# Attention weights normalised before the weighting of values, and local scores from 64 rows of keys each, in a fused attention and feed-forward block

## The chip, the cores and the metric

The kernel runs on one NeuronCore of a Trainium2 chip. The metric is the device time of one execution in microseconds (us). Before the change the median of 3 runs is 220.26 us (219.74 to 220.47).

## The reference, cut to what matters

Input x is 2 sequences of 1024 tokens with 128 features. The block is attention, residual and layer norm, then a gated feed-forward part, residual and layer norm.

```python
# local: 16 heads of 8 features, blocks of 32 queries, keys of the block and of the 32 tokens before it
sc  = where((j > i) & (j <= i + 32), Q @ K.T / sqrt(8), -inf)   # 32 queries x 64 keys, 32 of them allowed
local = softmax(sc) @ V
# latent: 8 heads of 8 features, keys and values are means over chunks of 16 tokens, 64 latents, causal by chunk
rem = (softmax(where(n <= s // 16, GQ @ GK.T / sqrt(8), -inf)) @ GV) @ r_out_w
gl  = sigmoid(sum(Q * gate_local_w))        # one number per token and head
gr  = sigmoid(sum(Q * gate_remote_w))
x = layernorm(x + (gl * local + gr * rem) @ w_out)
# feed-forward, hidden width 512: silu(xW1) * (xW2), gelu(hH1), gelu(hH2), W3
x = layernorm(x + ffn(x))
```

## The kernel before

The 2048 tokens are 16 **tiles** t of 128 tokens; 4 tiles are a **group** g (512 tokens), 8 tiles a sequence. A tile is 4 blocks of 32 queries. The feed-forward part works on 8 **batches** f of 2 tiles. Each engine has its own list of work items, written out in `ORDER` (lines 174 to 269): `scores.5` in the list "PE" is the call `scores(5)`. An engine works its list strictly in that order and waits on semaphores inside each item. There is no other scheduler, so an item that waits holds up everything behind it on its engine.

Per group: products with x of 512 columns (`proj`, L974) give q, k, v and the latent queries gq. ScalarE spreads q and gq into `qa` and `gqa` (L584, L600), in which the 4 strips a of 32 partitions hold one head group each, with zeros elsewhere. VectorE writes `kc` (L730), 4 copies of k, each masked to one of 4 lanes c of a strip. Two more products, `zl` and `zr` (L968), give the sums for the two gates, and ScalarE takes their tanh (L607); sigmoid(z) is (tanh(z/2) + 1) / 2.

Per tile, attention:

- `scores` (L997) makes one product of 128 rows and 256 moving columns per block of 32 queries: 4 lanes times 64 keys. Two blocks share one of the two banks of `scores_ps`.
- VectorE folds the 64 keys of a row onto the 32 allowed ones (`fold`, L769), takes the row maximum (`max`, L775) and subtracts it (`sub`, L782). ScalarE takes the exponential (`exp`, L614). VectorE transposes 32x32 blocks (`turn`, L796), GpSimd splits the result into the part for the previous block of keys and the part for the current one (`part`, L532).
- `pv` (L1052) weighs v, and 4 products with ones (L1055) give the denominators. The products have 32 output partitions each, a quarter of the array.
- The latent branch has `lscores` (L1017, one product per block, with 32 or 64 latents: the first 4 tiles of a sequence see 32), `lmax` (L788), `lshift` (L1027: PE adds the negative maximum), `lexp` (L621), `lturn` (L804), `lpv` (L1068, with ones for denominators at L1070).
- VectorE takes the reciprocals of the denominators over 128 columns (`recip` L824, `lrecip` L812) and multiplies (`weigh` L830, `lweigh` L818). `rem` (L1082) is the product with r_out_w, `rmt` (L840) its gating. GpSimd gates the local result (`gated`, L542), after one addition per group (`gate`, L522), and adds both (`comb`, L550). `y` (L1089) is the product with w_out, `res` to `eps` (L851 to L866) are residual and statistics, `rstd` and `x1_rows` (L499, L557) normalise on GpSimd, `x1_turn` (L1094) transposes, `x1_hi` and `x1_lo` (L671, L925) split the result into a rounded number and its rest.
- `pv` and `lpv` of all tiles share the bank `pv_ps`; `rem`, `y` and `x1_turn` share the bank `mix_ps`. `scores(t)` waits for `sub(t-1)`, `lscores(t)` for `lexp(t-1)`.

Per batch, feed-forward: four stages of products (L1103, L1107, L1119) with activations on ScalarE (`silu` L644, `gelu` L655, rounding `hi` L633), `mul` on VectorE (L876) and the rest `lo` on GpSimd (L512; batch 7 on VectorE, L884). The feed-forward part can start only once all weights are split and a flag is read (`split`, `check`, `flag`).

ScalarE loads a table whenever the next function is in another table (ACT_TABLE_LOAD).

## Time and profile before

| | |
|---|---|
| median of 3 runs | 220.26 us |
| the profiled execution | 218.24 us |
| its span (first to last instruction) | 216.5 us |
| so outside the span | 1.7 us |
| mean granted TensorE clock | 0.987 |

In rows of grouped instructions the columns are: line, engine, operation, output and inputs, shapes, count; then busy time of the group in us and mean duration of one in ns; then idle time of the engine just before them, with what ended it.
### The profile page before, as it was taken

What the parts mean: (1) busy time and instruction counts of PE and PEld (TensorE: products, weight loads), DVE (VectorE), ACT (ScalarE), POOL (GpSimd) and SP (SyncE); (2) the same over time, 40 slices, a digit from 0 to 9 for tenths busy, and PEclk for the clock granted to TensorE, in tenths of its full rate; (3) what the DMA queues carried; (4) which work ended last, traced back from release to release, by engine and by line L of the source; (5) the groups of instructions that cost most, each with busy time, mean ns of one, the idle gap of its engine ahead of it and who ended that gap; (6) DMA issues with size and microseconds to landing.
All of it is one profiled execution on the core that took longest, in us unless ns stands there. A gap on an engine that the chain in (4) does not pass through costs nothing.

```text
span 216.5 us, 5918 instructions
## 1 busy us (share of the span) xinstructions
PE 196.9 (91%) x2171; PEld 165.2 (76%) x2171; DVE 173.0 (80%) x418; ACT 167.1 (77%) x289; POOL 156.9 (72%) x166
## 2 busy tenths in 40 slices
PE   0879997997999999999999999999999999989960
PEld 0347784756788989878788979789899989979850
DVE  6489999999999888889978978989886669235663
ACT  2474688666799998777498889798898987999550
POOL 7035999867659868973879969679999879873221
PEclk9999999999999999999999999999999999999995
DMA  4880500100001000000000000200001000001001
GB/s 141 340 303 0 148 0 5 32 20 2 3 5 48 5 3 0 3 3 0 3 2 5 3 0 3 76 0 3 5 5 29 3 24 3 3 0 29 25 27 48
DMA packets 6481, 7.32 MB, mean 34 GB/s; under 512 B 688, under 2 KB 5168, under 8 KB 6192
## 3 DMA queue, kind: packets, MB, share of 16 engines
q1 hardware_dynamic: 6448, 6.86, 9.8%
q8 instruction: 23, 0.38, 0.7%
q14 instruction: 10, 0.08, 0.1%
HBM read 5.81 MB, written 1.05 MB: 32 GB/s over the span
## 4 chain that ended last, share of the span: by engine, by line
PE 67%; ACT 10%; DVE 8%; issue 7%; POOL 3%; DMA 2%; POOLq 0%; SPq 0%; DVEq 0%; ACTq 0%
PE ring L1103 16%; PE scores_ps L997 11%; PE ring L1107 10%; PE ring L1119 6%; PE ring L974 5%; PE lscores_ps L1017 5%; ACT gqa L600 3%; PE pv_ps L1052 2%; PE ring L968 2%; ACT qa L584 2%; DMA wp<-proj_w 2%; PE pv_ps L1068 2%; PE mix_ps L1082 2%; PE mix_ps L1089 2%; ACT h_hi L633 1%
## 5 line engine op out<-in xcount | busy, mean ns | idle before, releaser
L512 POOL TENSOR_TENSOR h_lo<-hf,h_hi 128x512 fp32r<-128x512 f32 x42 | 53.8, 1286 | 15.4 <-ACT h_hi L633 15.2
L1103 PE MATMUL ring<-h_hi,w_hi 128*128 128x256 f32 x288 | 49.1, 291 | 1.3 <-ACT h_hi L633 1.3
L532 POOL TENSOR_TENSOR prT<-pT,cst 128x512 f32<-128x512 f32 x32 | 40.7, 1282 | 2.7 <-DVE pT L796 2.6
L1103 PEld LDWEIGHTS ring<-h_hi,w_hi 128*128 128x128 f32 x288 | 39.6, 189 | 3.8 <-issue 1.8
L1107 PE MATMUL ring<-h_lo,w_hi 128*128 128x256 f32 x216 | 37.5, 281 | 0.0
L633 ACT ACTIVATE h_hi<-hf 128x512 fp32r<-128x512 f32 x48 | 30.1, 630 | 3.9 <-DVE hf L876 3.5
L655 ACT ACTIVATE hf<-ring,sc 128x256 f32<-128x256 f32 x64 | 27.5, 472 | 7.2 <-PE ring L1119 6.9
L1107 PEld LDWEIGHTS ring<-h_lo,w_hi 128*128 128x128 f32 x216 | 30.6, 188 | 0.4 <-DVE h_lo L884 0.4
L997 PE MATMUL scores_ps<-kc,qa 128*128 128x256 f32 x128 | 30.6, 382 | 0.0
L499 POOL TENSOR_TENSOR rs<-ve,negh 128x1 f32<-128x1 f32 (+1 forms) x24 | 14.7, 612 | 17.1 <-DVE ve L912 9.9
L997 PEld LDWEIGHTS scores_ps<-kc,qa 128*128 128x128 f32 x128 | 23.2, 191 | 3.3 <-issue 0.7
L974 PE MATMUL ring<-xT,wp 128*128 128x512 f32 x32 | 17.8, 657 | 6.5 <-DMA wp<-proj_w 6.2
L876 DVE SCALAR_TENSOR_TENSOR hf<-ring,sc,silu 128x256 f32<-128x256 f32 x32 | 14.6, 472 | 6.7 <-PE ring L1119 2.3
L505 POOL TENSOR_TENSOR w_lo<-hf,w_hi 128x2048 fp32r<-128x2048 f32 (+2 forms) x4 | 12.7, 3174 | 9.9 <-ACT w_hi L676 9.9
L644 ACT ACTIVATE silu<-ring,sc 128x256 f32<-128x256 f32 x32 | 14.7, 471 | 4.1 <-PE ring L1119 3.6
L1017 PE MATMUL lscores_ps<-gkc,gqa 128*128 128x128 f32 (+1 forms) x128 | 17.5, 280 | 0.0
L1103 PE MATMUL ring<-x_hi,w_hi 128*128 128x256 f32 x64 | 15.0, 315 | 2.4 <-DVE flag L937 1.5
L812 DVE RECIPROCAL rlden<-pv_ps 64x128 f32<-64x128 f32 x16 | 15.3, 959 | 1.2 <-PE pv_ps L1070 0.7
L655 ACT ACT_TABLE_LOAD x12 | 15.4, 1283 | 1.0 <-PE ring L1119 0.8
L824 DVE RECIPROCAL rden<-pv_ps 128x128 f32<-128x128 f32 x16 | 15.2, 949 | 0.7 <-PE pv_ps L1070 0.5
L600 ACT ACTIVATE gqa<-ring 32x512 f32<-32x512 f32 x16 | 9.4, 587 | 8.0 <-PE ring L974 7.7
L1017 PEld LDWEIGHTS lscores_ps<-gkc,gqa 128*128 128x128 f32 x128 | 15.5, 191 | 0.0
(100 smaller groups left out, 454.3 us busy)
## 6 DMA issues: line engine op xcount, KB each, us to landing
hf<-ffn_w SPq DMA_DIRECT2D x2, 1024.0 KB, 8.5
xT<-x_cols SPq DMA_DIRECT2D x4, 256.0 KB, 4.3
xr<-x_rows SPq DMA_DIRECT2D x4, 256.0 KB, 4.0
out<-fin SPq DMA_DIRECT2D x8, 128.0 KB, 1.8
hf<-ffn_w SPq DMA_DIRECT2D x1, 512.0 KB, 6.1
wp<-proj_w SPq DMA_DIRECT2D x1, 320.0 KB, 4.4
cst<-consts SPq DMA_DIRECT2D x1, 290.0 KB, 4.8
hf<-ffn_w SPq DMA_DIRECT2D x1, 256.0 KB, 2.7
```

The lines of the kernel that those rows point to most:

```text
L512: pool.tensor_tensor(h_lo[stage][:, c, x], hf[stage][:, c, x], h_hi[stage][:, c, x].bitcast(F32), ALU.subtract).then_inc(sem(f"lo{stage}_r ...
L532: pool.tensor_tensor(prT[t % 2][:, :, :, h, :].rearrange("p c b q -> p (c b) q"), pT[t % 2][:, :, :, :].rearrange("p c b q -> p (c b) q"), ...
L600: act.activation(gqa[r, :, a, :], bank(("gq", g))[r, :].rearrange("p (b q) -> p b q", q=W), ACT.Copy, scale=QK_SCALE).then_inc(sem("gqa_re ...
L633: act.activation(h_hi[stage][:, c, x], hf[stage][:, c, x], ACT.Copy).then_inc(sem(f"hi{stage}_ready"), 1)
L655: act.activation(hf[stage][:, m, 0:n], bank(use)[:, x:x + n], ACT.Gelu, scale=s_h[stage - 1][:, m:m + 1]).then_inc(sem(f"hidden{stage}_rea ...
L812: dve.reciprocal(rlden[:, :], pv_ps[64:128, 2, :]).then_inc(sem("rlden_ready"), 1)
L824: dve.reciprocal(rden[:, :], pv_ps[:, 1, :]).then_inc(sem("rden_ready"), 1)
L974: mm = pe.matmul(o[:, :], wp[:, w, :], xT[g % 2][:, :], start=True, stop=True)
L997: mm = pe.matmul(scores_ps[:, k, x:x + 256], qa[:, w // W, :, :].rearrange("p a q -> p (a q)"), kc[:, :, w:w + 2 * W], start=(b % 2 == 0 a ...
L1017: mm = pe.matmul(lscores_ps[:, b, :, 0:n], gqa[:, w // W, :, :].rearrange("p a q -> p (a q)"), gkc[(g // GPB) % 2][:, :, 0:n], start=False ...
L1103: pe.matmul(o, w_hi[w][:, c], hi[k], start=(start and k == 0), stop=False, skip_group_check=True)
L1107: pe.matmul(o, w_hi[w][:, c], lo[k], start=False, stop=False, skip_group_check=True)
```

## The change

- **Local scores.** The order of columns in wq, wk and the gate vectors is changed on the host, so that two lanes lie in the upper 64 partitions and two in the lower 64. `qa` is now written on all 128 partitions, scaled by a column that is one strip's mask (L584), and `kc` has 2 copies in place of 4. Each block has two products of 64 rows and 128 moving columns: rows 0 to 63 into bank 0, rows 64 to 127 into bank 1.
- **The gate as a key.** Each block of 32 keys in `kc` gets a 33rd column ahead of it that holds the local gate's vector. The score of a query with it is the gate's sum, and it lies in a column that the fold leaves unused. `th` (ScalarE, 16 numbers per row) takes its tanh from the scores' banks. `zl`, its tanh on 512 columns and `gate` go.
- **Normalised weights.** After the exponential VectorE sums each row (`sum`), takes the reciprocal of 16 numbers (`recip`) and multiplies by tanh + 1 (`fac`); GpSimd multiplies the 128x512 weights by it (`norm`), ahead of `turn`. The latent branch does the same with `lsub` (VectorE, in place of `lshift`), `lexp`, `lsum`, `lrecip`, `lnorm` (GpSimd). The products with ones, `weigh`, `lweigh`, `gated` and both reciprocals over 128 columns go. `remp` on ScalarE copies the latent result, and `comb` on VectorE adds `pv`'s bank and `rmt`.
- **Latent scores.** gq is projected as two halves of alternate blocks (4 instructions of 256 columns); `gqa` holds two blocks in one set of weights, and `lscores` has two products per tile in place of four, each with twice the columns. `lturn` is one instruction in place of two.
- **Banks.** `pv_ps` and `mix_ps` are replaced by two banks `side`, which all of `pv`, `lpv`, `rem`, `y` and `x1_turn` take in turn; each waits for the reader of the use two before it. `scores(t)` waits for `th(t-1)`, `lscores(t)` for `lsub(t-1)`.
- **The lists.** All four lists of `ORDER` are written anew. TensorE begins with q, gq, k; ScalarE with qa, qt, gqa. From the items of tile 15 on (`x1_turn.15`, `x1_hi.15`, `x1_lo.15`, `x1_rows.15`) each list holds what it held before but for one or two items: TensorE has `ffn.6.1.3` and `ffn.4.3.1` ahead of it now.

```diff
+def side_plan():
+    return {use: n for n, use in enumerate(use for use in work_of("PE") if use[0] in ("pv", "lpv", "rem", "y", "x1_turn"))}
...
     "PE": (
-        "proj.gq.0 proj.k.0 proj.q.0 proj.v.0 scores.0 proj.gkv.0 proj.zl.0 lscores.0 scores.1 lshift.0 proj.zr.0 "
...
+        "proj.q.0 proj.gq.0 proj.k.0 proj.v.0 scores.0 proj.gkv.0 lscores.0 proj.zr.0 scores.1 lscores.1 proj.gq.1 "
...
     "Pool": (
-        "comb.6 lo.2.0.0 lo.1.1.1 rstd.6 x1_rows.6 gated.7 lo.2.0.1 comb.7 part.9.0 front.k.3 gate.2 lo.1.2.0 "
...
+        "part.6.0 rstd.4 part.6.1 lo.0.2.0 x1_rows.4 lnorm.7 part.7.0 lo.0.2.1 lo.1.1.0 lo.1.1.1 rstd.5 lnorm.8 "
+        "norm.8 x1_rows.5 part.7.1 lnorm.9 norm.9 part.8.0 part.8.1 part.9.0 part.9.1 rstd.6 lo.1.2.0 lo.2.0.0 "
...
-        pv_ps = ps("pv_ps", [P, 4, 128])
-        mix_ps = ps("mix_ps", [P, 512])
+        side = [ps(f"side{i}", [P, 512]) for i in range(SIDE)]
...
-        kc = sb("kc", [P, NC, W + GN])
+        kc = sb("kc", [P, 2, GN // W + 1, 1 + W])
...
+        def wait_side(pe, use):
+            n = side_of[use] - SIDE
+            if n < 0:
+                return
+            kind, t = side_at[n]
+            reader = {"pv": "comb_ready", "lpv": "remp_ready", "rem": "rmt_ready", "y": "res_ready", "x1_turn": "x1_lo_ready"}[kind]
+            pe.wait_ge(sem(reader), t + 1)
...
+            def normal(t):
+                pool.wait_ge(sem("fac_ready"), t + 1)
+                r = pr[t % 2][:, :, :, :, :].rearrange("p x b y j -> p (x b y) j")
+                pool.tensor_tensor(r, r, fac[:, :].unsqueeze(2).to_broadcast([P, BPT * NC, W]), ALU.mult).then_inc(sem("norm_ready"), 1)
+            def latent_normal(t):
+                n = latents(t)
+                pool.wait_ge(sem("rlden_ready"), t + 1)
+                r = lpr[t % 2][:, :, :, 0:n].rearrange("p b c n -> p (b c) n")
+                pool.tensor_tensor(r, r, rlden[:, :].unsqueeze(2).to_broadcast([P, BPT * LC, n]), ALU.mult).then_inc(sem("lnorm_ready"), 1)
...
+            def gate_local(t):
+                act.wait_ge(sem("sub_ready"), t + 1)
+                if t >= 2:
+                    act.wait_ge(sem("fac_ready"), t - 1)
+                act.activation(th[t % 2][:, :], scores_ps[:, :, :].rearrange("p k (r x) -> p (k r) x", x=2 * W)[:, :, W - 1],
+                               ACT.Tanh, scale=0.5).then_inc(sem("th_ready"), 1)
+            def latent_out(t):
+                act.wait_ge(sem("lpv_done"), t + 1)
+                if t >= 1:
+                    act.wait_ge(sem("rem_mm"), t)
+                act.activation(remp[0:64, :], side_bank(("lpv", t))[0:64, 0:P], ACT.Copy).then_inc(sem("remp_ready"), 1)
...
+            def row_sum(t):
+                dve.wait_ge(sem("exp_ready"), t + 1)
+                if t >= 1:
+                    dve.wait_ge(sem("rden_ready"), t)
+                dve.tensor_reduce(den[:, :], pr[t % 2][:, :, :, :, :].rearrange("p x b y j -> p (x b y) j"), AX.X, ALU.add).then_inc(
+                    sem("den_ready"), 1)
+            def factor(t):
+                dve.wait_ge(sem("rden_ready"), t + 1)
+                dve.wait_ge(sem("th_ready"), t + 1)
+                if t >= 1:
+                    dve.wait_ge(sem("norm_ready"), t)
+                dve.scalar_tensor_tensor(out=fac[:, :], in0=th[t % 2][:, :], scalar=1.0, in1=rden[:, :],
+                                         op0=ALU.add, op1=ALU.mult).then_inc(sem("fac_ready"), 1)
+            def combine(t):
+                dve.wait_ge(sem("pv_done"), t + 1)
+                dve.wait_ge(sem("rmt_ready"), t + 1)
+                if t >= 1:
+                    dve.wait_ge(sem("y_mm"), t)
+                dve.tensor_tensor(comb[:, :], side_bank(("pv", t))[:, 0:P], rmt[:, :], ALU.add).then_inc(sem("comb_ready"), 1)
...
                 for b in range(BPT):
-                    k, x = b // 2, 256 * (b % 2)
-                    w = (i * BPT + b) * W
-                    mm = pe.matmul(scores_ps[:, k, x:x + 256], qa[:, w // W, :, :].rearrange("p a q -> p (a q)"), kc[:, :, w:w + 2 * W],
-                                   start=(b % 2 == 0 and not (first and b == 0)), stop=True, skip_group_check=True)
+                    w = i * BPT + b
+                    for k in range(2):
+                        r = slice(64 * k, 64 * k + 64)
+                        keys = kc[r, :, :, :].rearrange("p c b j -> p c (b j)")[:, :, w * (1 + W) + 2:w * (1 + W) + 2 + 2 * W]
+                        mm = pe.matmul(scores_ps[:, k, 128 * b:128 * b + 128], qa[r, w, :, :].rearrange("p a q -> p (a q)"), keys,
+                                       start=(b == 0 and not first), stop=True, skip_group_check=True)
...
-                for b in range(BPT):
-                    w = (i * BPT + b) * W
-                    mm = pe.matmul(lscores_ps[:, b, :, 0:n], gqa[:, w // W, :, :].rearrange("p a q -> p (a q)"), gkc[(g // GPB) % 2][:, :, 0:n],
+                for k in range(BPT // 2):
+                    w = i * BPT // 2 + k
+                    mm = pe.matmul(lscores_ps[:, 2 * k:2 * k + 2, :, 0:n].rearrange("p b c n -> p (b c) n"),
+                                   gqa[:, w, :, :].rearrange("p a q -> p (a q)"),
+                                   gkc[(g // GPB) % 2][:, :, :, 0:n].rearrange("p h c n -> p (h c) n"),
                                    start=False, stop=True, skip_group_check=True)
...
-                for c in range(NC):
-                    mm = pe.matmul(pv_ps[32 * c:32 * c + 32, 1, :], ones_a, pT[t % 2][:, c, :, :].rearrange("p b q -> p (b q)"),
-                                   start=False, stop=True, skip_group_check=True)
```

## Rows read from the trace of the kernel before

**Rows 1.** The page: busy time of each engine

```profile
PE 196.9 (91%) x2171; PEld 165.2 (76%) x2171; DVE 173.0 (80%) x418; ACT 167.1 (77%) x289; POOL 156.9 (72%) x166
```

**Rows 2.** Busy us of PE, PEld, DVE, ACT, POOL in three stages, then in one stretch

```profile
0.00:66.30 66.30, 54.97 (x561) 40.18 (x562) 59.01 (x120) 43.96 (x71) 44.89 (x46) 1.00 0.24 81
66.30:187.90 121.60, 121.15 (x1458) 106.26 (x1457) 100.11 (x254) 105.52 (x186) 101.01 (x111) 1.00 0.04 10
187.90:216.50 28.60, 20.80 (x156) 18.78 (x154) 13.86 (x45) 17.58 (x35) 11.01 (x12) 0.90 0.09 24
...
140.00:170.00 30.00, 30.00 (x405) 27.92 (x404) 25.75 (x71) 27.68 (x47) 26.70 (x30) 1.00 0.03 7
```

**Rows 3.** Timeline of POOL: x1_rows.3 and x1_rows.15, the stages' bounds

```profile
65.53 0.79 POOL L557 TENSOR_SCALAR x<-xr,mv,rs 128x128 f32<-128x128 f32 x1
...
187.11 0.80 POOL L557 TENSOR_SCALAR x<-xr,mv,rs 128x128 f32<-128x128 f32 x1 [0.18 <-POOL rs L499]
```

**Rows 4.** Timeline of PE (start, us, instructions): latent scores, pv, a stage's products, scores

```profile
16.66 1.08 PE L1017 MATMUL lscores_ps<-gkc,gqa 128*128 128x64 f32 x8
...
62.56 0.64 PE L1103 MATMUL ring<-h_hi,w_hi 128*128 128x256 f32 x4
...
65.75 1.11 PE L1017 MATMUL lscores_ps<-gkc,gqa 128*128 128x128 f32 x8
66.69 1.02 PE L974 MATMUL ring<-xT,wp 128*128 128x512 f32 x2
67.55 0.27 PE L1094 MATMUL mix_ps<-cst,x 128*128 128x128 f32 x1
67.75 0.67 PE L1052 MATMUL pv_ps<-prT,vx 128*32 128x32 f32 x40
68.24 0.41 PE L1055 MATMUL pv_ps<-pT,cst 128*32 128x128 f32 x8
68.46 0.28 PE L1068 MATMUL pv_ps<-lprT,gvx 128*32 128x128 f32 x2
...
68.80 0.28 PE L1070 MATMUL pv_ps<-lprT,cst 128*32 128x128 f32 x2
69.01 0.50 PE L1103 MATMUL ring<-x_hi,w_hi 128*128 128x256 f32 x2
...
71.22 1.89 PE L997 MATMUL scores_ps<-kc,qa 128*128 128x256 f32 x8
72.95 0.38 PE L1089 MATMUL mix_ps<-wo,comb 128*128 128x128 f32 x2
```

**Rows 5.** Groups of POOL by line

```profile
L532 POOL TENSOR_TENSOR prT<-pT,cst 128x512 f32<-128x512 f32 x32 | 40.7, 1282 | 2.7 <-DVE pT L796 2.6
...
L542 POOL TENSOR_TENSOR glo<-gate,loc 128x128 f32<-128x128 f32 x16 | 7.3, 458 | 1.0 <-DVE loc L830 1.0
...
L522 POOL TENSOR_SCALAR gate<-gate 128x512 f32<-128x512 f32 x4 | 6.0, 1500 | 0.0
```

**Rows 6.** Groups of DVE by line

```profile
L812 DVE RECIPROCAL rlden<-pv_ps 64x128 f32<-64x128 f32 x16 | 15.3, 959 | 1.2 <-PE pv_ps L1070 0.7
L824 DVE RECIPROCAL rden<-pv_ps 128x128 f32<-128x128 f32 x16 | 15.2, 949 | 0.7 <-PE pv_ps L1070 0.5
...
L782 DVE TENSOR_TENSOR pr<-scores_ps,mx 128x512 f32<-128x512 f32 x16 | 10.8, 677 | 0.2
L730 DVE TENSOR_TENSOR kc<-ring,cst 128x2048 f32<-128x2048 f32 x4 | 9.1, 2277 | 1.2 <-PE ring L974 1.2
...
L830 DVE TENSOR_TENSOR loc<-pv_ps,rden 128x128 f32<-128x128 f32 x16 | 4.4, 278 | 0.1
...
L788 DVE TENSOR_REDUCE lnmx<-lscores_ps 128x8 fp32r<-128x256 f32 x8 | 3.3, 409 | 0.4 <-PE lscores_ps L1017 0.4
```

**Rows 7.** Groups of ACT by line

```profile
L655 ACT ACT_TABLE_LOAD x12 | 15.4, 1283 | 1.0 <-PE ring L1119 0.8
...
L671 ACT ACTIVATE x_hi<-mix_ps 128x128 fp32r<-128x128 f32 x16 | 4.4, 275 | 2.5 <-PE mix_ps L1094 2.4
```

More of the change, by code:

```diff
@@ L72 @@
 RING = 3
+SIDE = 2
 NEG = -1.0e30
@@ L280, in seq_block @@
     use_at = {n: use for use, n in plan.items()}
+    side_of = side_plan()
+    side_at = {n: use for use, n in side_of.items()}
     with ExitStack() as ctx:
@@ L564, in _ @@
             do = {"front": front, "split": split_w, "lo": split_h, "rstd": first_rstd, "rstd2": second_rstd,
-                  "gate": gate_one, "part": part, "gated": gated_local, "comb": combine, "x1_rows": x1_rows}
+                  "part": part, "norm": normal, "lnorm": latent_normal, "x1_rows": x1_rows}
             for kind, *at in work_of("Pool"):
@@ L686, in _ @@
             act.activation(warm[:, 1:2], warm[:, 0:1], ACT.Exp).then_inc(sem("table_in"), 1)
[L687 removed]
+            do = {"out": out_of, "th": gate_local, "exp": exp, "lexp": latent_exp, "remp": latent_out, "silu": silu_of, "gelu": gelu, "hi": upper, "zs": down_out,
                   "x1_hi": x1_hi_cols, "split": split_w, "check": check_w}
@@ L941, in _ @@
             do = {"pool": pool_x, "out": out_of, "fold": fold, "max": row_max, "sub": subtract, "lmax": latent_max,
-                  "turn": turn, "lturn": latent_turn, "lrecip": latent_reciprocals, "recip": reciprocals,
-                  "lweigh": latent_weigh, "weigh": weigh, "rmt": gated_remote,
+                  "lsub": latent_subtract, "sum": row_sum, "recip": reciprocals, "fac": factor, "lsum": latent_sum,
+                  "lrecip": latent_reciprocals, "turn": turn, "lturn": latent_turn, "rmt": gated_remote, "comb": combine,
                   "res": first_sum, "stats": first_stats, "aggr": first_aggr, "eps": first_eps,
@@ L1184, with pad, by_lane @@
     x = f["L0_attn_x"].reshape(TOK, D)
-    def pad(w):
-        o = np.zeros((D, NA, 32), w.dtype)
-        o[:, :, 0:LC * HD] = w.reshape(D, NA, LC * HD)
+    def pad(w, *halves):
+        o = np.zeros((D, NA, 2, LC * HD), w.dtype)
+        for h in halves:
+            o[:, :, h] = w.reshape(D, NA, LC * HD)
         return o.reshape(D, 128)
+    def by_lane(w):
+        return w.reshape(-1, NA, NC, HD).transpose(0, 2, 1, 3).reshape(w.shape)
     def rows(w, n):
```

282 lines of the change are left out of this document (136 added, 146 removed), and 169 rows, old and new, of the table ORDER.

## The prediction

> **What bounds the kernel now.** I read the busy shares first [rows 1], which name TensorE and leave the other three engines at 72 to 80%. A share is a mean, so I cut the span at two items that both versions have in all lists, x1_rows.3 and x1_rows.15 [rows 3], and read each stage [rows 2]. In the **middle** (66.3 to 187.9 us) TensorE is busy for 121.15 of 121.60 us: it is the bound, and the others have 16 to 21 us of idle time each. In the **start** (0 to 66.3 us) no engine is full; VectorE has most, 59.0 us, of which the first microseconds clear buffers. In the **tail** (28.6 us) only feed-forward work is left. The reader should see that a saving on TensorE is worth its full length in the middle only as long as no other engine fills up.
>
> **TensorE, middle.** Paces are from start to start [rows 4].
>
> - Local scores: 8 instructions in 72.95 - 71.22 = 1.73 us per tile, 0.216 each, for 256 columns. After the change there are 16 instructions of 128 columns. The latent scores give the pace of 128 columns, 8 in 66.69 - 65.75 = 0.94, or 0.112 each after the first. If the upper and the lower 64 rows run side by side, a tile takes 8 x 0.112 = 0.90; if one after the other, 16 x 0.112 = 1.79. No row shows products of 64 rows. The nearest is pv, where four products on different quarters of the output columns run together: 40 instructions in 68.24 - 67.75 = 0.49 us of starts, 0.012 each, against 0.112. I take 0.90 and keep 1.79 for a rival. Saved: 8 tiles x 0.83 = 6.6.
> - The weight loads speak against this. 8 instructions with 64 columns of latent keys take 1.08 us, 8 with 128 columns 1.11 [rows 4]: the pace of 0.112 is not set by the columns alone, so it must be the load of 128x128 weights. Loads of 64 rows would have to overlap too. The Trainium skill (TensorE: Matmul & The Clock Gate, LDWEIGHTS) says that a load's time goes by its columns and not by its rows; by that rule alone the pair would take 1.79 and nothing would be gained, while the same page lets loads of different row groups overlap. The trace has neither case.
> - A change of shape costs something: from the last product of 32 output columns (68.80) to the next full one (69.01) is 0.21 us, where 0.11 is the pace, so about 0.09 per change. By the new list the middle has 56 changes and not 44: 12 x 0.09 = 1.1 lost. The Trainium skill (TensorEngine Tiling (Array Packing), Key Properties) says that changing the mode drains the engine; the 0.09 agrees.
> - Latent scores: with 32 latents 4 instructions in place of 8 at 0.112, saved 0.45 x 4 tiles = 1.8; with 64 latents the 4 have 256 columns at 0.216, the same time. lshift: 9 at about 0.25 (a full product of 256 to 512 columns, between 0.11 and 0.43) = 2.3. Products with ones: 68.46 - 68.24 = 0.22, x 11 = 2.4; those of lpv ran beside the products they go with (two rows within 0.01 us) and give nothing. zl: 67.55 - 66.69 = 0.86, x 2 = 1.7.
> - The new lists move work from the start into the middle: one k, one q (0.86 each), one pv (0.5), three items of stage 1 (8 products each at about 0.12, since four with the last one's latency take 0.64 [rows 4], so 0.96 each) and one transpose (0.2): 5.3.
>
> Sum: 121.15 - 14.8 + 1.1 + 5.3 = **112.8 us** in the middle.
>
> **GpSimd, middle.** Added: norm, 11 of 128x512 at 1.282 by part's row [rows 5] = 14.1; lnorm, 7 of 128x512 = 9.0 and 4 of 128x256 at about 0.73 (between 0.458 for 128 columns and 1.282 for 512) = 2.9; two more part, 2.6; one front, 0.3. Removed: 12 gated and 12 comb at 0.458 = 11.0, two gate at 1.50 = 3.0. Sum: 101.0 + 28.9 - 14.0 = **115.9 us**. The factor of norm is read with stride 0 inside; the row has it outside. Bounds 1.28 and 1.50 (gate's row), which would add up to 4.
>
> **VectorE, middle.** Removed: 11 pairs of reciprocals at 0.949 + 0.959 = 21.0, 22 multiplications at 0.278 = 6.1 [rows 6]. Added: 10 sum at 0.68 (another pass over 128x512, L782) = 6.8; lsub and lsum, each 4 at 0.41 and 5 at 0.68, 10.1; 12 comb at 0.278 = 3.3; 30 small ones (16 or 8 numbers) at 0.15, bounded by 0.12 (949 ns x 16/128) and 0.28, = 4.5. Other items moved: -0.8. Sum: 100.1 - 27.1 + 23.9 = **96.9 us**.
>
> **ScalarE, middle.** remp 11 x 0.275 [rows 7] = 3.0, th 9 x 0.22 (fewer numbers than remp, so bounded by 0 and 0.275) = 2.0; nine instructions moved in from the start (four of qa, one qt, three gelu, one hi), at 0.4 to 0.65 each, 5.0. Removed: two tanh of 512 columns, about 1.2; half the columns of 8 gqa instructions, 1.6; three table loads at 1.283 fewer by the new list (23 for 26), 3.9. Tanh took no load next to any of the other functions. Sum: 105.5 + 3.3 = **108.8 us**, give or take 2 for the estimated ones.
>
> So the bound moves. Before, the four sums were 121, 101, 106 and 100. After, they are 113, 116, 109 and 97: **GpSimd** is the fullest, 5 us below the old length, and TensorE and ScalarE stand close behind. TensorE's 8 us are worth at most 5.7. What is late next is what waits for GpSimd: turn for norm, pv for part, and the feed-forward products for lo, which stands behind norm in GpSimd's list whenever norm waits for fac, and fac for sum, exp and th. How full can the fullest engine be? TensorE as the bound was 99.6% full; GpSimd, unbound, 89% at best (140 to 170 us) [rows 2]. I take 97%, nearer the row of an engine that was the bound, since work queues up for such a one: 115.9 / 0.97 = 119.5. Bounds: 116.4 (99.6%) and 130 (89%). **Middle: 2.1 us saved.**
>
> Two edits I cost at nothing. The two banks in turn replace waits of the same kind, and with them pv no longer waits for the tile before; the new wait of scores for th puts ScalarE's list between VectorE and TensorE, and TensorE's own queue has 8 us to spare in the middle for it. If that cover is gone, a scores held up behind one table load costs 1.3 us each time. The load of the projection weights grows by one matrix ahead of the constants on SP's queue; the first product, now q, doesn't need it.
>
> **Start.** VectorE: removed 5 pairs of reciprocals 9.5, 10 multiplications 2.7, one kc and half of two more 4.6, two turn and the halves of lturn 2.7; added 6 sum 4.1, 7 lsub and 7 lsum 7.4, 4 comb 1.1, 18 small 2.7, one pool and one lmax 1.3. Net -2.9. But k is now TensorE's third product and not its second, some 1 us later, while qa is ready 2.4 us earlier. GpSimd's net here is small (5 norm and 5 lnorm in; 2 part, 2 gate, 4 gated, 4 comb and a front out: +1.1) and it has 21 us idle. I take **2 us**, bounds 0 and 4. **Tail:** the same work in the same order, 0.
>
> **Sum.** The profiled execution took 218.24 us, 1.7 outside its span of 216.5. 218.2 - 2.0 - 2.1 = 214.1. The median of the runs is 2.0 above the profiled one, so against the median 220.3 - 4.1 = **216.2 us**.
>
> **Rivals.**
>
> - *A, dense packing.* GpSimd is filled as TensorE was, 99.6%, and the start gives its upper bound. For: part, norm and lo are all ready early once TensorE has slack. Against: four engines within 20 us of one another in strict orders. 220.3 - 4 - 5.2 = 211.1 us.
> - *B, the 64-row products run one after the other*: the change doesn't do what its name says. For: loads set the pace of 0.112. Against: the quarters run together. TensorE's middle becomes 112.8 + 8 x 0.89 = 119.9, above GpSimd, at 99.6% 120.4; the start saves 1 at most. 220.3 - 1.2 - 1 = 218.1 us.
> - *C, slower: GpSimd's queue holds up the feed-forward part.* norm waits for a chain over three engines, and lo waits behind it. For: GpSimd is the slowest engine per element (1.282 us against VectorE's 0.677 for 128x512), and part, norm and lo now all pass through it. Against: the list puts norm early, and 89% was reached without need. It decides against the change once the middle exceeds 123.6 us, a filling below 93.8%; at 91% it is 127.4, so 220.3 - 2 + 5.8 = 224.1 us. A norm at 1.50 does the same at 97%.
>
> **Chances.** The forecast (97%, give or take 2) 0.44; A 0.18; B 0.13; C 0.25. A measurement here can tell 0.3%, 0.7 us. Faster by more: nearly all of the forecast, all of A and most of B, less C's mild cases, 0.68. Within: 0.09, from B and C. Slower: 0.23. The range runs from just below A's 211 to inside C's, 210 to 223. The cases on the faster side alone would span 210 to 219.
>
> **What would show it.** The changed profile should have GpSimd as its fullest engine in the middle, near 172 us in all, with norm at 1.28; TensorE some 20 us less busy. The 16 instructions of the local scores should start in pairs a few ns apart and take 0.9 us per tile; 1.8 means B. Waits of turn for norm or of TensorE for lo, each of more than a few us in total, mean C. ScalarE should have 29 table loads. I am wrong in the main step if GpSimd ends with more than 10% idle in the middle and the time still falls by more than 5 us: then the sums of single engines were not the limit.

## The result, and the profile after

The kernel took 211.68 us (median of 4 runs, 210.19 to 212.90) against 220.0 before (218.96 to 220.47): a ratio of 0.9625, interval 0.9553 to 0.9696. The forecast was 216.2 in a range of 210 to 223. The sign was right, and the move of 8.3 us was twice the forecast's 4.1.

The page of the kernel after: busy time of each engine, to be read against [rows 1].

```profile
PE 181.5 (87%) x1997; PEld 151.8 (72%) x1997; DVE 163.5 (78%) x448; ACT 161.1 (77%) x314; POOL 165.7 (79%) x162
```

The same in the three stages, cut at the ends of x1_rows.3 and x1_rows.15 (columns as in [rows 2]: stretch, length, PE, PEld, DVE, ACT, POOL, granted clock of TensorE):

```profile
0.00:64.72 64.72, 46.58 (x468) 33.31 (x469) 51.18 (x132) 38.35 (x72) 44.42 (x44) 0.92 0.25 84
64.72:180.80 116.08, 113.82 (x1370) 99.18 (x1369) 98.40 (x268) 104.38 (x206) 110.19 (x110) 1.00 0.04 11
180.80:209.80 29.00, 21.13 (x163) 19.30 (x161) 13.95 (x49) 18.36 (x38) 11.04 (x12) 0.93 0.09 25
```

Against [rows 2] the start is 1.6 us shorter, the middle 5.5 shorter, the tail 0.4 longer. With 0.15 us more outside the span that makes 6.55 us, the whole difference of the two profiled executions (218.24 to 211.69). The medians differ by 8.3: the profiled execution of before lay 0.7 to 2.2 us below its timed runs, and what made those longer is in no trace here.

What the reader is to see is the second row, the middle. TensorE is busy for 98% of the middle, GpSimd for 95%. The forecast had them at 112.8 and 115.9 us, the other way round. GpSimd's groups by line (line, operation, output and inputs, count, busy us, mean ns, idle ahead), against [rows 5]:

```profile
L551 POOL TENSOR_TENSOR prT<-pT,cst 128x512 f32<-128x512 f32 x32 | 40.7, 1282 | 2.7 <-DVE pT L868 2.0 <-PE side L1107 0.7
L558 POOL TENSOR_TENSOR pr<-pr,fac 128x512 f32<-128x512 f32 x16 | 16.8, 1051 | 4.5 <-DVE fac L846 3.8
...
L564 POOL TENSOR_TENSOR lpr<-lpr,rlden 128x512 f32<-128x512 f32 x8 | 8.4, 1047 | 0.3 <-DVE rlden L861 0.3
```

`part` (L551) costs what it did; `norm` (L558) and `lnorm` (L564) cost 1.05 us for 128x512, not `part`'s 1.28. The local scores, timeline of TensorE (start, us, line, instructions), against [rows 4]:

```profile
60.23 1.16 PE L1061 MATMUL scores_ps<-kc,qa 64*128 64x128 f32 x16
61.33 0.74 PE L1153 MATMUL ring<-h_hi,w_hi 128*128 128x256 f32 x4
```

From this start to the next line's start is 1.10 us. The last pair of the 16 starts 0.89 us after the first, and the rest is that pair's own time and the change of shape: 0.90 for the 16, as forecast.

### The profile page after: what moved, and what is told of

It reads as the page before. It is cut to its first block, busy times and chain, and to the rows that moved or that the text cites. A ratio compares the mean times of both kernels' runs of the same rounds, so it can differ in the third digit from the quotient of the medians.

```text
span 209.8 us, 5651 instructions
## 1 busy us (share of the span) xinstructions
PE 181.5 (87%) x1997; PEld 151.8 (72%) x1997; DVE 163.5 (78%) x448; ACT 161.1 (77%) x314; POOL 165.7 (79%) x162
## 3 DMA queue, kind: packets, MB, share of 16 engines
HBM read 5.88 MB, written 1.05 MB: 33 GB/s over the span
## 4 chain that ended last, share of the span: by engine, by line
PE 49%; POOL 14%; issue 6%; DVE 6%; ACT 2%; DMA 1%; POOLq 0%; DVEq 0%; ACTq 0%
PE ring L1153 17%; PE ring L1157 10%; PE ring L1169 6%; POOL h_lo L536 6%; PE side L1107 3%; PE lscores_ps L1081 3%; PE scores_ps L1061 3%; POOL prT L551 3%; POOL rs L523 2%; PE side L1121 2%; PE side L1139 2%; POOL pr L558 1%; DVE fin L971 1%; POOL x L571 1%; DVE vx L769 1%
## 5 line engine op out<-in xcount | busy, mean ns | idle before, releaser
L551 POOL TENSOR_TENSOR prT<-pT,cst 128x512 f32<-128x512 f32 x32 | 40.7, 1282 | 2.7 <-DVE pT L868 2.0
L1153 PEld LDWEIGHTS ring<-h_hi,w_hi 128*128 128x128 f32 x288 | 38.9, 188 | 4.8 <-ACT h_hi L658 1.7
L1157 PE MATMUL ring<-h_lo,w_hi 128*128 128x256 f32 x216 | 37.7, 280 | 0.2 <-POOL h_lo L536 0.2
L1061 PE MATMUL scores_ps<-kc,qa 64*128 64x128 f32 x256 | 19.6, 294 | 1.6 <-ACT th L627 1.6
L1061 PEld LDWEIGHTS scores_ps<-kc,qa 64*128 64x128 f32 x256 | 16.3, 195 | 5.9 <-ACT th L627 4.3
L558 POOL TENSOR_TENSOR pr<-pr,fac 128x512 f32<-128x512 f32 x16 | 16.8, 1051 | 4.5 <-DVE fac L846 3.8
L1036 PE MATMUL ring<-xT,wp 128*128 128x512 f32 x24 | 14.2, 692 | 6.0 <-DMA xT<-x_cols 6.0
L1153 PE MATMUL ring<-x_hi,w_hi 128*128 128x256 f32 x64 | 15.6, 327 | 2.3 <-DVE x_lo L979 1.3
L1169 PE MATMUL ring<-h_lo,w_hi 128*128 128x256 f32 x72 | 15.0, 280 | 0.0
L1081 PE MATMUL lscores_ps<-gkc,gqa 128*128 128x128 f32 (+1 forms) x64 | 14.2, 344 | 0.0
L597 ACT ACTIVATE qa<-ring,cst 128x512 f32<-128x512 f32 x16 | 9.6, 686 | 5.8 <-PE ring L1036 5.8
L1169 PE MATMUL ring<-x_lo,w_hi 128*128 128x256 f32 x64 | 14.0, 301 | 0.0
```

The costliest lines, as they stand in the source:

```text
L551: pool.tensor_tensor(prT[t % 2][:, :, :, h, :].rearrange("p c b q -> p (c b) q"), pT[t % 2][:, :, :, :].rearrange("p c b q -> p (c b) q"), ...
L558: pool.tensor_tensor(r, r, fac[:, :].unsqueeze(2).to_broadcast([P, BPT * NC, W]), ALU.mult).then_inc(sem("norm_ready"), 1)
L1061: mm = pe.matmul(scores_ps[:, k, 128 * b:128 * b + 128], qa[r, w, :, :].rearrange("p a q -> p (a q)"), keys, start=(b == 0 and not first), ...
L1081: mm = pe.matmul(lscores_ps[:, 2 * k:2 * k + 2, :, 0:n].rearrange("p b c n -> p (b c) n"), gqa[:, w, :, :].rearrange("p a q -> p (a q)"), ...
L1153: pe.matmul(o, w_hi[w][:, c], hi[k], start=(start and k == 0), stop=False, skip_group_check=True)
L1157: pe.matmul(o, w_hi[w][:, c], lo[k], start=False, stop=False, skip_group_check=True)
```

## The experiments

Each kernel is the changed kernel with the edit shown, in part where it is long; where no edit is shown, the kernel combines edits that are. The changed kernel itself ran again beside the first of them: 211.5 us (211.21 to 212.4), ratio 0.9614 (0.9575 to 0.9653), middle 116.02, TensorE 113.94, GpSimd 110.10. Times below are medians, and ratios, with their 95% intervals, are against the kernel before the change.

Three names that come up often: `fin` (L971) is VectorE's final normalisation of a feed-forward batch, two instructions of 128x128 per batch; `st` is the statistics for it; `x_lo` (L979) is the remainder of x1, which frees the bank that TensorE's next `rem` or `y` needs. A **hold** is a VectorE instruction whose record is far longer than usual while GpSimd works.

> The changed kernel as it is, once more, as the base of the runs beside it: 211.7 us, with the stretch between the ends of x1_rows of tiles 3 and 15 at 116 us, TensorE busy 113.8 us of it and GpSimd 110.2 us. Its spread from run to run is what the others are read against.

**Pairs undone.**

```diff
-                for b in range(BPT):
-                    for k in range(2):
+                for k in range(2):
+                    for b in range(BPT):
```

> The 64-row score products are issued bank by bank, not in pairs, so no two run side by side. The trace has pairs 112 ns apart, eight pairs to a tile, 0.9 us; one by one they would take 16 times about 110 ns, 1.75 us, so TensorE works 0.85 us more per tile: 6.8 us for the eight tiles in the middle and as much for the eight in the start, where part of it lies in TensorE's waits. Theory (TensorE is the bound of the middle): the middle goes from 116 to 122 or 123 us, the time from 211.7 to 219 to 224 us. Rival (GpSimd's queue is what paces the middle, TensorE 98% busy by coincidence of waits inside it): the first 3 us or so are taken up, middle about 119 us, time 215 to 217. Rival (the products were never concurrent in effect): no change, 211.7.

215.4 us, 0.9797 (0.9742 to 0.9851). The timeline of one tile, and the middle:

```profile
83.19 1.71 PE L1061 MATMUL scores_ps<-kc,qa 64*128 64x128 f32 x16
84.83 1.13 PE L1036 MATMUL ring<-xT,wp 128*128 128x512 f32 x2
```

```profile
67.86:187.10 119.24, 117.11 (x1375) 103.18 (x1373) 98.79 (x268) 104.47 (x206) 110.09 (x109) 1.00 0.04 10
```

A tile takes 1.64 us in place of 1.10, 0.54 more and not the expected 0.85: three of the 16 products still started within 6 ns of another, where one half's last products met the other half's first. Over eight tiles that is 4.3 us more work for TensorE. The middle grew by 3.2 us, with TensorE 98.2% busy again. So the pairs are real (the forecast's rival B is out), and three quarters of the added TensorE work show in the time. The prediction cited the Trainium skill (TensorE: Matmul & The Clock Gate, LDWEIGHTS) that loads of different row groups can overlap. The traces agree: in the kernel after, the two weight loads of a pair start 6 to 7 ns apart.

**GpSimd's load taken away.**

```diff
-                r = lpr[t % 2][:, :, :, 0:n].rearrange("p b c n -> p (b c) n")
-                pool.tensor_tensor(r, r, rlden[:, :].unsqueeze(2).to_broadcast([P, BPT * LC, n]), ALU.mult)
+                r = lpr[t % 2][:, 0, 0, 0:1]
+                pool.tensor_tensor(r, r, rlden[:, 0:1], ALU.mult)
```

> The normalisation of the latent weights on GpSimd is cut to one column (what is left out: the division of the latent weights by their sum). GpSimd loses 7.7 us in the middle (7 of 1.05 us and 4 of 0.62 us, less 0.19 us each), 110.2 becomes about 102.5 us. Theory (TensorE bounds the middle): the middle stays at 115 to 116 us, time 210.5 to 211.7. Rival (GpSimd's queue paces it): the middle falls by 3 us or more, time 207 to 209.

211.1 us, 0.9583 (0.9544 to 0.9623):

```profile
65.93:181.90 115.97, 113.47 (x1371) 99.21 (x1370) 97.58 (x268) 104.38 (x206) 102.63 (x109) 1.00 0.04 11
```

GpSimd does 7.5 us less, and the middle is the same to 0.1 us. GpSimd is not what paces it.

**GpSimd at the forecast's price.** A small extra product stands ahead of each `norm`; the same stands ahead of each `lnorm` with 64 latents.

```diff
+                pool.tensor_tensor(extra[:, t, :], cst[:, 0:32], cst[:, 32:64], ALU.mult)
                 pool.tensor_tensor(r, r, fac[:, :].unsqueeze(2).to_broadcast([P, BPT * NC, W]), ALU.mult)
```

> A GpSimd product of 128x32 on scratch ahead of each weight normalisation (16) and of each latent one of 64 latents (8), about 0.24 us each by a line through 128x256 at 617 ns and 128x512 at 1047 ns. That gives the normalisations the price that the prediction took, 1.28 us for 128x512, and GpSimd 11 + 7 of them in the middle, 4.3 us: 110.2 becomes 114.5 us. Theory (the mis-sized price alone made the forecast of the middle too high, GpSimd at 115.9 us filling 97%): the middle goes from 116 to 118 to 119.5 us and the time to 214 to 215.5 us, near the forecast of 216.2. Rival (TensorE bounds the middle and GpSimd has room up to TensorE's 113.8 us and packs to 98% or more): the middle stays within 1 us of 116, the time at 211.5 to 213.

218.2 us (216.84 to 219.51), 0.9907 (0.9872 to 0.9943): outside both expectations. The middle, and 6.5 us of it:

```profile
64.14:187.10 122.96, 116.01 (x1369) 101.61 (x1368) 101.85 (x268) 104.24 (x206) 113.47 (x128) 0.97 0.04 10
173.50:180.00 6.50, 5.75 (x61) 5.50 (x62) 3.71 (x13) 2.35 (x5) 1.38 (x3) 0.50 0.07 20
```

GpSimd is only 92% full, so this is not a full GpSimd. The timeline of that place has TensorE, VectorE and GpSimd (in brackets the idle time ahead and what ended it):

```profile
168.59 0.27 PE L1148 MATMUL side<-cst,x 128*128 128x128 f32 x1
174.25 0.77 PE L1143 MATMUL side<-wo,comb 128*128 128x128 f32 x2 [5.38 <-DVE x_lo L983]
...
167.31 6.59 DVE L975 TENSOR_SCALAR fin<-fin,mv,rs 128x128 f32<-128x128 f32 x2
173.82 0.28 DVE L983 TENSOR_TENSOR x_lo<-side,x_hi 128x128 fp32r<-128x128 f32 x1
...
166.60 0.82 POOL L575 TENSOR_SCALAR x<-xr,mv,rs 128x128 f32<-128x128 f32 x1
167.37 1.31 POOL L537 TENSOR_TENSOR h_lo<-hf,h_hi 128x512 fp32r<-128x512 f32 x1
168.63 2.49 POOL L552 TENSOR_TENSOR prT<-pT,cst 128x512 f32<-128x512 f32 x2
171.07 2.49 POOL L537 TENSOR_TENSOR h_lo<-hf,h_hi 128x512 fp32r<-128x512 f32 x2
178.68 2.52 POOL L537 TENSOR_TENSOR h_lo<-hf,h_hi 128x512 fp32r<-128x512 f32 x2 [5.12 <-ACT h_hi L662]
```

Two `fin` on VectorE, 0.34 us each as a rule, took 6.59 us together, the first of them 6.33. It ended within 0.1 us of the fifth of five GpSimd products that ran one behind the other, and after that fifth one GpSimd had nothing to do for 5.1 us. `x_lo` stood behind `fin` in VectorE's list, and TensorE's `y` waited for `x_lo`. TensorE idled for 5.4 us and then had a granted clock of 0.50, the lower of its two levels, for 6.5 us.

The kernel after has the same in small. Of its 16 `fin` three took 1.3 to 1.5 us, two of them at this place:

```profile
167.09 2.70 DVE L971 TENSOR_SCALAR fin<-fin,mv,rs 128x128 f32<-128x128 f32 x2
```

In the kernel before no `fin` took longer than 0.62 us.

**TensorE's load taken away.**

```diff
-                    close(outs, 0, [x1_hi[:, x]], [x1_lo[:, x]]).then_inc(sem("ab_mm"), 1)
+                    close(outs[:1], 0, [x1_hi[:, x]], [x1_lo[:, x]]).then_inc(sem("ab_mm"), 1)
```

> TensorE's load is cut: the product of x1's low part with the weights is left out for the second half of the hidden columns of the gated layer (what is left out: that correction term), two matmul instructions of 0.21 us in each of 32 units, some 27 of them in the middle, so 113.9 us of TensorE's work there becomes about 102.5. GpSimd stays at 110.1 us. Theory (TensorE bounds the middle and GpSimd stands close behind): the middle falls from 116 by 2 to 5 us, to 111 to 114, where GpSimd's 110.1 stops it; time 207 to 209.5. Rival (GpSimd already paces it): no change, 211 to 212. Rival (other waits pace both): in between, with neither engine over 95%.

214.4 us, 0.9731 (0.9696 to 0.9766): less work, and 3 us slower than the changed kernel. It too had one `fin` of 6.35 us (no other over 0.4). The expectation overrated the edit twice. It removes one instruction per unit and not two, 24 of 48 in the middle, and each costs 0.12 us from start to start and not its 0.21 us of duration. The starts of these products add up to 6.8 us before the edit and 4.2 to 4.3 with it, so 2.6 us of work are gone and not 11.

**Prices and holds by themselves.** This is a probe: behind the kernel's end, GpSimd products of 128x512 in six forms, and then VectorE instructions started while such products run.

> The changed kernel, and behind its end a measurement, so its time is some 65 us longer and says nothing. First, with VectorE idle, GpSimd products of 128x512 in six forms, four of each: three plain operands; plain in place; second operand a 32-wide row repeated 16 times; the same written in strided halves, as the causal parts are; second operand one value per 32 elements; the same in place, as the normalisation is. Theory: the operand with one value per 32 elements is what makes it cheaper, 1.05 us in both of its forms against 1.28 us in the other four. Rival: working in place makes it cheaper, 1.05 us in both forms in place. Then six times four GpSimd products in a row, 5 us, with two VectorE instructions of 128x128 started under them: the final normalisation as it is (tensor_scalar, one SBUF operand), the same as a product with a second SBUF operand, a sum of two SBUF operands, the tensor_scalar from PSUM, the statistics, and a row sum. Theory (a tensor_scalar within SBUF waits for a gap between GpSimd's instructions): the first takes up to 5 us in place of 0.34, the last three stay at 0.2 to 0.35 us; the two forms with a second SBUF operand are open. Rival (the long ones seen were chance or a wait for the semaphore): all six at their usual durations.

GpSimd's timeline, four products each: plain; plain in place; a row of 32 repeated; the same into strided halves; one value per 32; that in place.

```profile
209.22 4.92 POOL L613 TENSOR_TENSOR room<-room,xr 128x512 f32<-128x512 f32 x4 [0.29 <-DVE fin L1015]
214.22 4.92 POOL L613 TENSOR_TENSOR room<-room,xr 128x512 f32<-128x512 f32 x4
219.22 4.92 POOL L613 TENSOR_TENSOR room<-room,cst 128x512 f32<-128x512 f32 x4
224.22 4.92 POOL L613 TENSOR_TENSOR room<-room,cst 128x512 f32<-128x512 f32 x4
229.21 4.06 POOL L613 TENSOR_TENSOR room<-room,cst 128x512 f32<-128x512 f32 x4
233.35 4.06 POOL L613 TENSOR_TENSOR room<-room,cst 128x512 f32<-128x512 f32 x4
```

From start to start that is 1.219 us for the first four forms and 1.004 for the last two. The operand with one value per 32 elements makes it cheaper, in place or not; nothing else tried does. That is `norm`'s form. Then VectorE, two instructions of each form, each time under four GpSimd products (4.92 to 5.02 us):

```profile
237.72 2.48 DVE L1051 TENSOR_SCALAR x<-x,mv,rs 128x128 f32<-128x128 f32 x2 [28.65 <-POOL warm L621]
242.93 2.59 DVE L1052 SCALAR_TENSOR_TENSOR x<-x,mv,rs 128x128 f32<-128x128 f32 x2 [2.73 <-POOL warm L621]
248.23 2.60 DVE L1054 TENSOR_TENSOR x<-x 128x128 f32<-128x128 f32 x2 [2.71 <-POOL warm L621]
253.54 0.73 DVE L1055 TENSOR_SCALAR x<-ring,mv,rs 128x128 f32<-128x128 f32 x2 [2.71 <-POOL warm L621]
258.75 0.49 DVE L1056 BATCH_NORM_STATS2 st<-x 128x6 f32<-128x128 f32 x2 [4.48 <-POOL warm L621]
263.96 0.48 DVE L1057 TENSOR_REDUCE mx<-x 128x1 f32<-128x128 f32 x2 [4.72 <-POOL warm L621]
```

The tensor_scalar within SBUF and both forms with two SBUF operands are held, each instruction for one GpSimd product; the one from PSUM, the statistics and the row sum are not. The Trainium skill (SBUF — State Buffer, Who interferes with whom) says that VectorE can contend with GpSimd in a tensor_scalar and in any instruction with two SBUF inputs, never in a tensor_reduce, and that whoever comes first has the shared ports for its whole instruction. The probe agrees; the hold of 6.3 us over five GpSimd instructions goes beyond it.

**The other form of fin.**

```diff
-                    dve.tensor_scalar(fin[f % 2][:, i, :], fin[f % 2][:, i, :], mv2[:, i, 0:1], rs2[:, i:i + 1],
+                    dve.scalar_tensor_tensor(out=fin[f % 2][:, i, :], in0=fin[f % 2][:, i, :], scalar=mv2[:, i, 0:1],
+                                             in1=rs2[:, i:i + 1].to_broadcast([P, D]), op0=ALU.subtract, op1=ALU.mult)
```

> The final normalisation on VectorE is written as a scalar_tensor_tensor with the reciprocal deviation spread along the row, in place of the tensor_scalar; the same arithmetic, 16 instructions. Three of them took 1.3 to 1.5 us in the trace, under GpSimd instructions, the others 0.34. Theory (the tensor_scalar form is what is held up, and the other form is not): none over 0.5 us, VectorE 3 us less busy in the middle, the middle shorter by 0 to 2 us, time 209.5 to 211.7, since three holds of 1 us stood partly on the chain. Rival (any form with SBUF operands is held up): the same long ones, no change. Rival (the second operand is dearer): each 0.4 us or more, no gain.

210.8 us, 0.9572 (0.9533 to 0.9610), which is not told apart from 0.9614; two were still held, for 1.53 and 1.36 us.

The same form with less TensorE work, and with the restored price:

> The kernel with less TensorE work (what is left out: the low-part products of the second half of the gated layer), and the final normalisation as a scalar_tensor_tensor. Without the second edit one normalisation of 128x128 took 6.35 us, while five GpSimd instructions ran one behind the other, and the time rose from 211.5 to 214.4. In the probe the other form was held for one GpSimd instruction at a time, 1.3 us. Theory (the long hold cost the time, and TensorE's load does bound the rest): no instruction of the normalisation over 1.6 us, the middle falls from 118.9 to 111 to 114 us, time 207 to 209.5. Rival (the slower time came from something else, the clock or the order): stays at 213 to 215. Rival (GpSimd paces the middle): the hold is gone but the middle stays at 116, time 211 to 212.

> The kernel with the small GpSimd products that restore the forecast price of the normalisations (4.6 us of GpSimd in the middle), and the final normalisation as a scalar_tensor_tensor. Without the second edit one of them took 6.33 us, TensorE waited 5.4 us for what was behind it, its clock then fell to half for 7 us, and the time rose from 211.5 to 218.2. Theory (the price by itself costs little, as GpSimd has room, and the hold made the rest): no hold over 1.6 us, middle 116 to 118, time 211 to 213.5. Rival (GpSimd at 114.7 us paces the middle as forecast, at 97%): middle 118 to 119.5, time 213.5 to 215.5.

214.5 us (0.9740) and 217.8 us (0.9868), with holds of 6.42 and 6.41 us at the same place. The theory that this form can be held by only one GpSimd instruction fell.

**fin of three batches on ScalarE.**

```diff
+                    act.activation(fin[f % 2][:, i, :], fin[f % 2][:, i, :], ACT.Identity, scale=rs2[:, i:i + 1],
+                                   bias=nmr[:, i:i + 1]).then_inc(sem("fin_ready"), 1)
```

> The final normalisation of the first three FFN batches (six instructions, all three that were held) moves from VectorE to ScalarE, with a small VectorE and a small GpSimd product per batch for its offset; ScalarE has its own way into SBUF. Cost: ScalarE 6 times about 0.28 us, GpSimd 3 times 0.2, VectorE 3 times 0.15 less 6 times 0.34 and 3.6 us of holds. Theory (the holds behind GpSimd cost 1 to 2 us even in the kernel as it is, since one stands in front of TensorE's wait for x1's low part): time 209.5 to 211. Rival (they are hidden): 211.5 as before, within 0.5 us. Rival (ScalarE, 104 us busy of 116 in the middle, now comes too late): 212 to 213.

> The small GpSimd products that restore the forecast price, with that normalisation on ScalarE, where nothing of it can be held behind GpSimd. With it on VectorE the same kernel had 218.2 us, and 217.8 with the other form of the instruction, both with one hold of 6.3 us. Theory (the hold, not GpSimd's load, made the loss): no VectorE instruction over 1.6 us, no wait of TensorE over 1.5 us in the middle, middle 116 to 118.5 us, time 211 to 214. Rival (GpSimd at 114 to 115 us of the middle is itself the bound, at the 97% of the forecast): middle 118 to 120, time 214 to 216. Rival (the hold falls on another instruction): 217 to 218.

> The kernel with less TensorE work (what is left out: the low-part products of the second half of the gated layer), with that normalisation on ScalarE. With it on VectorE this kernel was slower than the whole one, 214.4 against 211.5, with a hold of 6.35 us. Theory (without the hold less TensorE work shortens the middle until GpSimd stands in the way): middle 111 to 114.5 us, time 207 to 210. Rival (GpSimd paces the middle already): middle 115.5 to 116, time 211 to 211.5. Rival (the hold falls on another instruction): 213 to 215.

The first has this edit alone, the second the restored price too, the third less TensorE work too: 214.7, 215.0 and 213.7 us. The holds of `fin` were gone, but the longest waits of VectorE in the first (total us, times, longest) are new ones, of the next batch's `st` for ScalarE's `fin`, and TensorE waits for the `x_lo` behind it:

```profile
DVE st L968 <- ACT fin L707: 7.5, 2, 4.4
PE side L1148 <- DVE x_lo L995: 2.7, 1, 2.7
```

I had put `fin` too late in ScalarE's list. The runs decide nothing on the hold. They do show one thing: between the first two of them the restored price costs 0.3 us.

**The held instruction replaced in its place.** `fin` of the second batch becomes a row sum, a form that the probe found free, in the two kernels that were slow. Its two normalisations are left out.

```diff
+                    if f == 1:
+                        dve.tensor_reduce(spare[:, i:i + 1], fin[f % 2][:, i, :], AX.X, ALU.add).then_inc(sem("fin_ready"), 1)
+                        continue
```

> The small GpSimd products that restore the forecast price (4.6 us in the middle), and the two final normalisations of the second FFN batch, the ones that were held, replaced in their place by row sums of the same 128x128 (what is left out: the normalisation of those 256 rows). The probe had row sums under GpSimd's products at 0.28 us, not held. Everything else, the waits too, is as in the run with 218.2 us. Theory (the hold made the loss, the price by itself costs little): no wait of TensorE over 2 us in the middle, middle 115.5 to 117.5, time 211 to 213. Rival (GpSimd at 114 us and more is the bound, the forecast's step): middle 118 to 119.5, time 213.5 to 215.5. Rival (another cause): 217 to 218.5.

> The kernel with less TensorE work (what is left out: the low-part products of the second half of the gated layer), and the two final normalisations of the second batch replaced by row sums in the same way (what is left out: the normalisation of those 256 rows). Theory (TensorE's work bounds the middle down to where GpSimd stands): middle 111 to 114 us, time 207 to 209.5. Rival (GpSimd at 110 us, with its waits, already paces the middle): middle 115 to 116, time 210.5 to 211.5. Rival (another cause than the hold made this kernel slow): 213 to 215.

211.6 us, 0.9609 (0.9553 to 0.9665), and 209.2 us, 0.9503 (0.9444 to 0.9562). The middle of the first, then of the second:

```profile
64.54:181.43 116.89, 114.23 (x1376) 99.83 (x1375) 96.45 (x268) 104.92 (x208) 113.60 (x128) 1.00 0.04 10
```

```profile
63.03:177.31 114.28, 112.00 (x1349) 97.29 (x1348) 94.69 (x268) 104.01 (x207) 109.99 (x110) 1.00 0.04 11
```

This settles what made the two kernels slow: the hold at this place made 6.6 of the 6.7 us (218.2 to 211.6), and 5.2 us in the other (214.4 to 209.2). Against the kernel after, GpSimd's 3.5 us more cost the middle 0.9, and TensorE's 2.6 us less shorten it by 1.7, with TensorE at 98.0% and GpSimd at 96.2%. The kernel after keeps its two short holds in this comparison; a run of it with the row sums was not made. So how much of the 0.9 and the 1.7 they hide is not shown. It is probably little: the kernels with the other form of `fin` and no long hold have a middle of 115.6 to 115.7 us for 116.0, and TensorE's longest wait in the middle is for `x_lo` in all three, 0.98 us with the short holds (in the repeated run) and 0.96 in both without.

**The clock in the start.** bf16 products whose results nobody uses (0.21 us each) fill TensorE's waits: 12 ahead of the first latent scores, 8 at the flag, 5 ahead of the first feed-forward unit.

```diff
+                    for _ in range(12):
+                        pe.matmul(lscores_ps[:, :, :, :].rearrange("p b c n -> p (b c n)"), idb[:, :],
+                                  maskb[:, 64:65].to_broadcast([P, 512]), start=True, stop=True, skip_group_check=True)
```

> Filling matmuls (bf16, 512 columns, about 0.21 us each) in three of TensorE's waits of the start: 12 ahead of the first latent scores, 8 while the flag is fetched, 5 ahead of the first FFN unit. The trace has the granted clock at half for 10 to 14 us of the start in three stretches, each behind such a wait; the kernel before had none of these in its start. Theory (the idle time ahead is what lowers the clock, and the start waits for TensorE): the stretches behind the filled waits vanish, the one at 34 us stays, mean clock of the start 0.96 or more in place of 0.90, start 1 to 2 us shorter, time 209.5 to 211. Rival (the start is bound by the chain over the other engines, or the gap is made up later): clock up, time the same. Rival (the fillers run past the waits): slower by up to 1.5 us.

209.7 us, 0.9502 (0.9463 to 0.9541). The kernel after has stretches like these, first the wait and then what follows it, with the granted clock fallen to 0.50:

```profile
15.00:17.40 2.40, 0.04 (x2) 0.07 (x3) 2.31 (x5) 0.25 (x1) 2.40 (x2) 1.00 0.07 27
18.50:21.50 3.00, 3.00 (x18) 1.79 (x16) 2.38 (x7) 1.60 (x4) 1.90 (x1) 0.50 0.00 0
```

The repeated run of the kernel after had three stretches at 0.50 in its start. With the fillers only the one that begins at 32 us is left, and the start took 63.1 us for 65.0. Then the fillers and the other form of `fin` together, with a fourth place filled or with ScalarE's copy of the second group's latent queries moved ahead:

> Both parts that gained, together: fillers in TensorE's waits of the start and the final normalisation as a scalar_tensor_tensor, and a fourth place with 11 fillers, ahead of the second group's latent keys, where TensorE waits 2.6 us for ScalarE and the clock fell to half for 3 us behind it. Theory (the gains are in different stages and add up): 209.7 less 0.7 for the form, and 0.5 to 1 for the fourth place: 208 to 209 us, clock full up to the tail. Rival (the fourth place runs past its wait, or the start there waits for other engines): 209 to 210.

> The first three places of fillers and the form of the final normalisation, and on ScalarE the copy of the second group's latent queries (1.6 us in four pieces) ahead of the third FFN weight's upper part (1.9 us), not behind it; GpSimd began that weight's lower part 2.9 us after the upper was there, so it need not wait. TensorE waited 2.6 us for that copy. Theory: the wait falls to under 1 us, the half clock behind it goes, the start is 1.5 to 2 us shorter, time 207 to 208.5. Rival (the start is bound by VectorE there, whose queue runs full): 208.5 to 209.5, the same as without the swap.

```diff
-exp.2 split.2 out.gq.1 remp.1
+exp.2 out.gq.1 split.2 remp.1
```

208.1 us, 0.9449 (0.9414 to 0.9483), and 208.0 us, 0.9461 (0.9426 to 0.9496): both are faster than the kernel before and the kernel after. The start of the first:

```profile
0.00:61.88 61.88, 50.28 (x504) 33.88 (x505) 50.84 (x132) 38.27 (x72) 44.49 (x44) 1.00 0.25 88
```

The last has `fin` on ScalarE in place of the other form.

> Fillers in three waits of TensorE in the start, ScalarE's copy of the second group's latent queries ahead of the third weight's upper part, and the final normalisation of three batches on ScalarE. The first two with the other form of the normalisation gave 208.0 us. Theory (the holds cost 1 to 2 us more in that place): 206 to 207.5. Rival (they were hidden): 207.8 to 208.5.

211.9 us, 0.9662 (0.9610 to 0.9714): the same waits as above, of `st` for ScalarE's `fin` (7.4 us in two) and of TensorE for `x_lo` (2.7 us), stand in its trace.

## Why the prediction was wrong in size

- **TensorE, middle: right.** 112.8 forecast, 113.8 measured; pairs at 0.90 us per tile. ScalarE has 29 table loads, as forecast. VectorE has 98.4 us for 96.9, ScalarE 104.4 for 108.8.
- **GpSimd, middle: the step that failed**, "norm, 11 of 128x512 at 1.282 by part's row". The prediction saw that the operand has its stride 0 inside and yet bounded the price from 1.28 upward only. Measured: 1.052 us (11 norm), 1.047 (7 lnorm) and 0.618 (4 lnorm of 128x256), 4.6 us less in sum. Of the other 1.1 us, 0.7 is overlap: the prediction added durations, and a product of 1.28 us takes 1.22 from start to start. 115.9 became 110.2.
- **The bound: wrong in consequence.** "So the bound moves" to GpSimd did not come true. At 110.2 us GpSimd by the forecast's own 97% asks for 113.6 us, and the middle took 116.1 with TensorE 98.0% busy. The experiments say the same: 7.5 us off GpSimd changed nothing, 4.3 us more on TensorE cost 3.2, and 2.6 less, without the hold, gave 1.7. So TensorE stayed the bound. Its busy time fell by 7.3 us, and the middle by 5.5 of these.
- **How full an engine gets: too full for TensorE.** The filling of 97% was no bad guess for GpSimd: with 113.6 us of GpSimd the middle was 116.9. But with the right prices the prediction's fillings (99.6% for a TensorE that is the bound) would have put the middle at 113.6, now 2.5 us too short. TensorE lay idle for 2.3 us, where it was 0.45 before the change; one wait for `x_lo` is 1.05 of it. In every kernel here without a long hold or a new wait it is 97.7 to 98.5% busy. Why it does not come back to 99.6% stays open.
- **The threshold for the main step** (GpSimd over 10% idle) was not reached: GpSimd was idle for 5%. GpSimd's total was 165.7 us and not near 172, and TensorE's fell by 15.4 us and not some 20. Rival A, at 211.1 us, comes nearest to the time, but by coincidence: it had GpSimd filled to 99.6% and 4 us off the start.
- **What the price alone is worth.** Had `norm` cost what the forecast said, the forecast would still not have come out: the kernel with the restored price runs at 211.6 without the hold and at 218.2 with it. Rival C (224.1) had a queue of GpSimd that delays TensorE by waits for its results. These runs have a delay of another kind, of a VectorE instruction that had started and is held while GpSimd works. No step of the prediction had that. That VectorE and GpSimd share a port would explain the classes in the probe, but no trace shows the port.
- **Start and tail: right in sum, in part by luck.** -1.6 and +0.4 us for -2 and 0. The 2 us were worked out from VectorE, net -2.9, but its busy time in the start fell from 59.0 to 51.2, by 7.8; 2.6 of that are memory clears that its sum left out. The start did not follow. One thing that held it back is TensorE's clock, which was 1.00 there before [rows 2] and 0.92 after; filling the waits made the start 1.9 us shorter with three places and 2.8 to 3.1 with the fourth.
- **The rest.** Of the 4.5 us between 216.2 and 211.7, the middle is 3.4. Start, tail and what lies outside the span are -1.0. The remaining 2.0 are the step from the profiled execution to the median, which the kernel after doesn't have (211.69 and 211.68).

## What to carry on

Price a new instruction by a row with the same pattern of operands, and where there is none, bound the price below as well as above. Add up paces from start to start, not durations. Where GpSimd runs many instructions one behind the other, look at which VectorE instructions it can hold (the forms that the probe found held), above all one in front of something that TensorE waits for. When work is taken from TensorE, look for idle time that halves its clock, and fill it.

## What the hardware showed that was not expected

- GpSimd's product of 128x512 float32 takes 1.219 us from start to start, and 1.004 if one operand has one value per 32 elements.
- One VectorE instruction of 0.34 us took 6.33 to 6.42 us under five GpSimd products in four kernels, and 1.4 to 1.5 in eight others, in the same place of the same order. In all four long cases GpSimd stood idle for 4.6 to 5.2 us after the fifth product, so the hold ended with GpSimd's run of work. In the eight others and in the probe VectorE got in while GpSimd went on. What decides between the two stays open.
- Float32 products of 64 rows, on the upper and the lower half of the rows in turn, run side by side: 16 in 0.90 us, where 16 mostly one after the other took 1.44 (first to last start).
